# A fused attention and FFN kernel on eight cores: every engine's instruction order redone, with roundings on ScalarE and the FFN's first group on another PSUM bank

## The chip, the cores and the metric

The kernel runs on the 8 cores of one Trainium2 chip. Each core works on 4 of the 32 sequences and shares nothing with the others. The metric is the device time of one launch, in microseconds (us), of the slowest core.

## What is computed

The reference, cut to what matters (x and ctx are 32 x 64 x 512; q comes from the layer norm of x along its last axis, k and v both from ctx):

```python
x = x + xattn(layernorm(x), ctx, ctx)
x = x + ffn(layernorm(x))

def xattn(q, k, v):                       # 8 heads of 64 channels, n = 512 positions
    qh, kh, vh = Wq @ q, Wk @ k, Wv @ v   # each split into heads
    qh = softmax(qh, over channels of the head) * 64 ** -0.5
    kh = softmax(kh, over positions)
    context = kh @ vh.T                   # 64 x 64 per head
    out = Wo @ (context.T @ qh) + bo
    return out / norm(out, over channels) * g * 8

def ffn(h):                               # rows of 512
    h = layernorm(h) * gamma + beta
    h = quant_linear(h, w1, b1)           # rows of h and of w1 rounded to 8-bit steps
    h = gelu(h)
    return quant_linear(h, w3, b3)
```

## The kernel before

A core's four sequences are its blocks b = 0 to 3. The program is raw: each engine has its own list of instructions, written out by hand, and semaphores order them across engines. Each engine takes its list in order, so one waiting instruction holds all behind it. On TensorE (lines 1200 to 1339) and VectorE (lines 829 to 1015) instructions of several blocks are interleaved, one by one. SyncE (SP) issues all DMAs in one list (lines 219 to 262), and a wait in it holds the DMAs behind it. GpSimd's steps are also chained by a semaphore, `POOL_STEPS` (line 43).

For each block:

- ScalarE or VectorE rounds ctx to fp32r (`c_hi0` L648 for block 0 on VectorE, `prep_c` L428 for the others on ScalarE); the remainder, x minus rounded x, is put in the other 64 partitions (`c_lo0` L652, GpSimd's `c_lo` L294), so a product is nearly exact. The same is done for Wk (`wk_hi`, `wk_lo0`, `wk_lo1`), Wq (`wq_hi`, `wq_lo`) and for q = layernorm(x). The norm's mean and variance come from `input_stats` and `input_moments` on VectorE; the inverse root is nine small steps, `rsqrt("p0", ...)` for block 0 and one `rsqrt("p1", ...)` for blocks 1 to 3 together; `input_shift` makes the shift. Then `prep_q` (ScalarE, L433) makes rounded q, `q_n0` and `q_lo0` (VectorE, block 0) or `q_n` and `q_lo` (GpSimd) the remainder. SP copies the rounded halves to second tiles (`aux_rows`, SBUF to SBUF).
- `guard(b, 0..7)` on TensorE (L1031) computes rough logits into bank A, four for k and four for q, and `maximum(b, 0..7)` on VectorE (L683, L685) takes their maxima. `k_row` and `q_rows` (L1040, L1047) turn the maxima into rows in bank X, which ScalarE copies (L443, L447).
- `logits(b, 0..7)` (L1069 to L1073) computes the exact logits less the maxima into the banks B, and ScalarE's `exp` (L454) follows.
- `kv(b, 0..3)` (L1084) sums kh and v into bank G, `kv_copy` (L460, ScalarE) copies it, and `m_rows` (L1096) multiplies it by A, the product of Wo and Wv, which `a_products` (L1196) computes once into bank U and `a_copy` on VectorE (L639) copies. `m_sums` and `m_normalise` (L691, L701) give M.
- `attend(b, 0..3)` (L1114) multiplies by M into U, `head_sums` (L710) and `divide` (L717) on VectorE normalise by head, and three tree adds on GpSimd (`halve`, L315 to L319) add the eight heads. For block 3 only j = 0 and 1 go to GpSimd (`halve_last`, L327 to L331); j = 2 and 3 are one `tensor_reduce` each on VectorE (`heads_last`, L726), into Y.
- `square` and `squares_sum`, a further `rsqrt` (n0, n1, n23) and `normalise` (L767) are the L2 norm.

The FFN works on two groups of two blocks, g = 0 and 1. w1 and w3 (1 MB each) are loaded (L240, L253), their rows' largest values found by `weight_max` (L732), rounded by GpSimd's `weight_rows` (L339), transposed on TensorE (L1128) and copied by ScalarE (L464). Per group: `residual_transpose` (L1144) into bank X; `ffn(g, ...)` on VectorE (x1, bn, aggr, x1g, z, amax1, s1, inv1, u, amax2, s2, inv2, f); `first_round` (ScalarE, L481) or round1 and round2 (VectorE, L810); `ffn_transpose`, `transposed` (L486) and `ffn_matmul` (L1177). Group 0 uses bank B[0] for transposes and B[1] for products, group 1 G and A. `residual_bias`, `first_bias` and `first_out` (L356, L345, L350) are GpSimd's. `keep_warm` (L1187) issues products of zeros between TensorE's real ones.

`X_USERS` (line 56) is the order in which bank X is used; `x_free` makes each user wait for the one before. The scaling of g (`g_scale`, L644) waits for five loads on one semaphore, that of g and of the four rows gamma, beta, b1, b3, each one 2 KB row read by all 128 partitions (L243 to L245).

Of the kernel before, what the change touches and what calls it, by code (L numbers as in the profile page):

```python
# [74 lines left out]
def build(nc, x2, c2, ctxT, xg, wq2, wk2, wv, woT, bo, g2, gamma, beta, w1, b1, w3, b3, out):  # L75
# [14 lines left out]
    with ExitStack() as es:  # L90
# [70 lines left out]
        ffn_in, stored = sem("ffn_in"), [sem(f"stored{g}") for g in range(NG)]  # L161
        cA_in, qA_in = [sem(f"cA_in{b}") for b in range(NB)], [sem(f"qA_in{b}") for b in range(NB)]
        pool_done, const_v, const_t = sem("pool_done"), sem("const_v"), sem("const_t")
        bo_in, table_a, round_a = sem("bo_in"), sem("table_a"), sem("round_a")
# [1217 lines left out]
```

## Time and profile before

| What | Value |
|---|---|
| Median of 3 runs | 107.31 us (106.95 to 110.13) |
| The profiled execution's own time | 107.3 us |
| Its span, first to last instruction, slowest core | 105.6 us (all cores 103.0 to 105.6) |
| Busy: TensorE, VectorE, ScalarE, GpSimd | 90.0, 86.1, 45.1, 49.7 us |
| Mean granted TensorE clock of core 5 | 0.967 of full |

The span is what the trace shows; about 1.7 us of the execution's time lie around it. Busy times are shares of the whole span and mix stages with different limits. In the rows, PE is TensorE, PEld its weight load, DVE VectorE, ACT ScalarE, POOL GpSimd and SPq the queue of SyncE; a granted clock of 1.00 is 2.4 GHz and 0.50 is 1.2 GHz.

### The profile page before, as it was taken

How to read it: one execution, taken by the hardware profiler on the slowest of the kernel's cores; microseconds unless marked ns; L12 is line 12 of the kernel's file. 1: busy time of each engine (PE TensorE's matmuls, PEld its weight loads, DVE VectorE, ACT ScalarE, POOL GpSimd, SP SyncE). 2: the span in 40 equal slices, each digit the busy share in tenths (PEclk: the TensorE clock that was granted, in tenths of full speed). 3: DMA queues.
4: the chain of work that ended last, by engine and by line, in shares of the span. 5: the costliest groups of instructions: out<-in, count | busy, mean ns of one | idle time of the engine just before them, and what ended most of it. 6: DMA issues, size and time to landing. Idle time of an engine off the chain costs nothing.

```text
span 105.6 us, 1626 instructions; the slowest of 8 cores (103.0 to 105.6 us)
## 1 busy us (share of the span) xinstructions
PE 90.0 (85%) x529; PEld 56.0 (53%) x529; DVE 86.1 (82%) x231; ACT 45.1 (43%) x76; POOL 49.7 (47%) x69
## 2 busy tenths in 40 slices
PE   5964993599889999999999999998999698999920
PEld 2222750265556666687864867677974253353400
DVE  5929999967857998998999863897999999949490
ACT  4002058015958643477740467045565205055600
POOL 5897363700647548702784636090987031040040
PEclk9998599759999999999999999999999999999999
DMA  2989996988987673000000000000000000000005
GB/s 64 189 269 307 328 354 256 140 121 109 71 209 143 134 242 155 0 0 0 9 0 0 3 0 0 6 0 0 0 3 0 0 6 0 0 0 0 0 0 199
DMA packets 4250, 8.76 MB, mean 83 GB/s; under 512 B 658, under 2 KB 1170, under 8 KB 3986
## 3 DMA queue, kind: packets, MB, share of 16 engines
q1 hardware_dynamic: 4242, 8.66, 33.3%
q8 instruction: 4, 0.07, 0.3%
q14 instruction: 4, 0.03, 0.1%
HBM read 7.09 MB, written 0.52 MB: 72 GB/s over the span
## 4 chain that ended last, share of the span: by engine, by line
PE 42%; DVE 29%; DMA 17%; issue 4%; SPq 4%; ACT 1%; DVEq 0%
DMA b3B<-b 11%; PE G L1084 10%; PE U L1114 9%; DMA x_rows<-x 5%; PE A L1031 5%; PE B L1072 3%; PE B L1073 3%; PE B L1069 3%; DVE V L717 3%; PE B L1070 2%; DVE pst L665 2%; DVE am L803 2%; PE G L1096 2%; DVE Y L726 2%; DVE cin L826 2%
## 5 line engine op out<-in xcount | busy, mean ns | idle before, releaser
L1084 PE MATMUL G<-Ek,cT 128*65 128x512 f32 x32 | 16.7, 621 | 0.0
L1114 PEld LDWEIGHTS U<-Mblk,Eq 128*128 128x128 f32 x112 | 14.4, 190 | 2.7 <-DVE V L717 1.2
L1114 PE MATMUL U<-Mblk,Eq 128*128 128x130 f32 x112 | 15.0, 276 | 0.3 <-ACT Eq L454 0.3
L315 POOL TENSOR_TENSOR t<-V 128x512 f32<-128x512 f32 x6 | 7.7, 1278 | 14.9 <-DVE V L717 14.8
L1187 PE MATMUL U<-warm 128*128 128x512 bf16 x57 | 13.8, 379 | 0.2 <-DVE V L717 0.2
L454 ACT ACTIVATE Ek<-B 128x512 f32<-128x512 f32 x16 | 9.1, 594 | 9.8 <-PE B L1070 9.6
L685 DVE TENSOR_REDUCE nmq<-A 128x8 bf16<-128x512 f32 x16 | 10.6, 683 | 2.6 <-PE A L1031 2.6
L454 ACT ACTIVATE Eq<-B 128x512 f32<-128x512 f32 x16 | 9.3, 595 | 5.8 <-PE B L1073 5.7
L1031 PE MATMUL A<-wqS,qS 128*128 128x512 f32 x16 | 8.0, 528 | 3.8 <-issue 2.8
L683 DVE TENSOR_REDUCE nmk<-A 128x1 bf16<-128x512 f32 x16 | 10.6, 680 | 0.7 <-PE A L1031 0.5
L1031 PE MATMUL A<-cS,wkS 128*128 128x512 f32 x16 | 8.4, 558 | 2.7 <-DVE nmk L683 2.5
L717 DVE TENSOR_TENSOR V<-U,rs 128x512 f32<-128x512 f32 x14 | 9.6, 686 | 0.2
L1187 PEld LDWEIGHTS U<-warm 128*128 128x128 bf16 x57 | 5.3, 98 | 5.2 <-DVE V L717 0.3
L1187 PE MATMUL G<-warm 128*128 128x512 bf16 x16 | 6.7, 551 | 1.3 <-DVE magic L831 1.3
L1072 PE MATMUL B<-qS,wqS 128*128 128x512 f32 x16 | 7.4, 465 | 0.0
L1069 PE MATMUL B<-wkS,cS 128*128 128x512 f32 x16 | 7.2, 452 | 0.0
L1031 PEld LDWEIGHTS A<-wqS,qS 128*128 128x128 f32 x16 | 3.2, 203 | 6.6 <-issue 3.7
L1070 PE MATMUL B<-wkA,cA 65*128 65x512 f32 x16 | 6.6, 410 | 0.0
L1073 PE MATMUL B<-qA,wqA 72*128 72x512 f32 x16 | 6.4, 397 | 0.0
L710 DVE RECIPROCAL rs<-U 128x8 f32<-128x8 f32 x14 | 2.9, 204 | 4.3 <-PE U L1114 4.3
L1084 PEld LDWEIGHTS G<-Ek,cT 128*65 128x65 f32 x32 | 4.5, 143 | 3.4 <-issue 1.9
L1031 PEld LDWEIGHTS A<-cS,wkS 128*128 128x128 f32 x16 | 3.2, 210 | 5.7 <-DVE nmk L683 3.3
(156 smaller groups left out, 181.5 us busy)
## 6 DMA issues: line engine op xcount, KB each, us to landing
cin<-c SPq DMA_DIRECT2D x4, 256.0 KB, 7.4
x_rows<-x SPq DMA_DIRECT2D x4, 256.0 KB, 7.9
fw_raw<-w SPq DMA_DIRECT2D x1, 1024.0 KB, 10.3
x_rows<-w SPq DMA_DIRECT2D x1, 1024.0 KB, 5.6
cT<-ctxT SPq DMA_DIRECT2D x1, 520.0 KB, 8.3
cA<-cS SPq DMA_DIRECT2D x4, 128.0 KB, 5.6
qA<-qS SPq DMA_DIRECT2D x4, 128.0 KB, 4.0
xr<-xg SPq DMA_DIRECT2D x2, 256.0 KB, 13.3
```

The source lines that it names most:

```text
L454: act.activation(dst, B[n % 2][:, :], ACT.Exp).then_inc(exp_a, 1)
L683: ins = dve.tensor_reduce(nmk[:, b, n, GUARD:KK], guard_bank(i), AX, ALU.max, negate=True)
L685: ins = dve.tensor_reduce(nmq[:, b, n - 4, GUARD:KQ], guard_bank(i).rearrange("p (h d) -> p h d", h=H), AX, ALU.max, negate=True)
L717: dve.tensor_tensor(V[j // 2][:, j % 2, :, :].rearrange("p (q h) c -> p q h c", q=NP), u_buffer(b, j)[:, :].rearrange("p (q s) -> p q s", ...
L1031: pe.matmul(guard_bank(i), lhsT, rhs, start=True, stop=True).then_inc(guard_t, 1)
L1069: pe.matmul(bank, cS[b][:, cols], wkS[:, :], start=True, stop=False)
L1070: last = pe.matmul(bank, cA[b][:, cols], wkA[b % 2][:, :], start=False, stop=True)
L1072: pe.matmul(bank, wqS[:, cols], qS[b][:, :], start=True, stop=False)
L1073: last = pe.matmul(bank, wqA[:, cols], qA[b][:, :], start=False, stop=True)
L1084: last = pe.matmul(G[0:KK, :], cT[:, b, j, :], Ek[b % 2][:, j, :], start=j == 0, stop=j == NJ - 1)
L1114: last = pe.matmul(bank[:, q * UW:q * UW + MW], Eq[b][:, q, j * P:(j + 1) * P], Mblk[b % 2][:, q, :], start=True, stop=True)
L1187: pe.matmul(bank[:, 0:512], warm[:, 0:P], warm[:, :], start=True, stop=True)
```

## The change

1. **Roundings.** `c_hi0`, `wk_hi`, `wq_hi` and both `a_copy` move from VectorE to ScalarE (`prep_c(0)`, `wk_hi`, `wq_hi`, `a_copy`), each with a semaphore of its own. The memsets of `nmk` and `nmq` move from VectorE to GpSimd (steps `nmk0`, ninth, and `nmq0`, sixth), and the first `maximum` waits for them.
2. **The input norm's rsqrt** is split in three: p0 for block 0, p1 for block 1, p2 for blocks 2 and 3.
3. **Loads.** g is loaded early with a semaphore of its own. The four rows come as one tile, spread over the partitions by the host (`rowsB`, 128 x 4 x 512), in one DMA of 1 MB, for which `x1g` of group 0 and `residual_bias` wait. w1 is issued behind the copy of q(1), w3 ahead of the copies of c(3) and q(3).
4. **Bank X** serves the first FFN group's transposes and products; B[0] and B[1] are no longer used by it. Four users are added to `X_USERS`.
5. **heads_last** becomes three adds for each of j = 2 and 3.
6. **Every list** (POOL_STEPS, ScalarE, VectorE, TensorE, SP) has another order, and `keep_warm` other places and counts.

The core of the diff:

```diff
 X_USERS = [ ...
-    ("scales", 1), ("residual", 1),
+    ("scales", 1), ("residual", 1), ("ffn_in", 0), ("ffn_out", 0), ("ffn_in", 1), ("ffn_out", 1),
 ]
+P_OF = {"p0": (0, 1), "p1": (1, 2), "p2": (2, 4)}
...
-        T_BANK = B[0], G
+        T_BANK = X, G
...
# SP
             sp.dma_start(xin[0][:, :], x2[0]).then_inc(x_in[0], 16)
+            sp.dma_start(g8[:, :], g2).then_inc(g_in, 16)
             sp.dma_start(wq_raw[:, :], wq2).then_inc(wq_in, 16)
...
+            aux_rows(0, q_hi, qS, qA, qA_in)
             sp.dma_start(Aext[C:KK, 0, 0:C], bo.rearrange("(a c) -> a c", a=1)).then_inc(bo_in, 16)
-            sp.dma_start(fw_raw[0][:, :, :], w1).then_inc(w_in[0], 16)
-            aux_rows(0, q_hi, qS, qA, qA_in)
-            aux_rows(1, c_hi, cS, cA, cA_in)
-            sp.dma_start(g8[:, :], g2).then_inc(ffn_in, 16)
-            for dst, src in ((gammaB, gamma), (betaB, beta), (b1B, b1), (b3B, b3)):
-                sp.dma_start(dst[:, :], src.rearrange("(a n) -> a n", a=1).broadcast_to((P, N))).then_inc(ffn_in, 16)
-            for g in range(NG):
-                sp.dma_start(xr[g][:, :], xg[g]).then_inc(xr_in[g], 16)
-            aux_rows(1, q_hi, qS, qA, qA_in)
-            for b in range(2, NB):
-                aux_rows(b, c_hi, cS, cA, cA_in)
-                aux_rows(b, q_hi, qS, qA, qA_in)
+            aux_rows(2, c_hi, cS, cA, cA_in)
+            sp.dma_start(ffn_rows[:, :, :], rowsB).then_inc(ffn_in, 16)
+            aux_rows(1, c_hi, cS, cA, cA_in)
+            sp.dma_start(xr[1][:, :], xg[1]).then_inc(xr_in[1], 16)
+            aux_rows(1, q_hi, qS, qA, qA_in)
+            sp.dma_start(xr[0][:, :], xg[0]).then_inc(xr_in[0], 16)
+            sp.dma_start(fw_raw[0][:, :, :], w1).then_inc(w_in[0], 16)
+            aux_rows(2, q_hi, qS, qA, qA_in)
             sp.wait_ge(pool_done, pool_at(f"q_lo{NB - 1}"))
             sp.dma_start(fw_raw[1][:, :, :], w3).then_inc(w_in[1], 16)
+            aux_rows(3, c_hi, cS, cA, cA_in)
+            aux_rows(3, q_hi, qS, qA, qA_in)
...
# ScalarE
+            prep_c(0)
+            wk_hi()
             prep_c(1)
+            wq_hi()
             k_row(0)
             exp(0, 0)
+            prep_q(0)
             exp(0, 1)
-            prep_q(0)
+            a_copy(0)
+            exp(0, 2)
             prep_c(2)
...
# VectorE, the start of the new list
+            c_lo0()
             identity_copy("identb", identb)
+            wk_lo0()
+            maximum(0, 0)
+            maximum(0, 1)
             input_stats(0)
+            maximum(0, 2)
+            maximum(0, 3)
             input_moments(0)
+            rsqrt("p0", "w", "seed", "sq0", "cubic", "poly", "y0", "wy", "half", "y1")
+            input_shift("p0")
+            input_stats(1)
+            q_n0()
+            input_moments(1)
+            q_lo0()
...
+            def heads_last(j, level):
+                v, half = V[1][:, j % 2, :, :], hsum[:, j % 2, :, :]
+                if level == 4:
+                    dve.wait_ge(divide_v, NJ * (NB - 1) + j + 1)
+                    ins = dve.tensor_tensor(half[:, 0:4, :], v[:, 0:4, :], v[:, 4:8, :], ALU.add)
...
# VectorE, the tail of the new list
+            ffn(0, "z")
             normalise(2)
             normalise(3)
+            ffn(0, "amax1", "s1", "inv1")
+            ffn(1, "x1", "bn", "aggr")
+            rsqrt("r1", "w", "seed")
             ffn(1, "x1g")
+            rsqrt("r1", "sq0", "cubic", "poly", "y0", "wy")
+            ffn(0, "u")
             rsqrt("r1", "half", "y1")
             ffn(1, "z", "amax1", "s1", "inv1", "round1")
             ffn(0, "amax2", "s2", "inv2")
+            ffn(1, "u_0", "u_1", "ub_0", "ub_1", "top_0", "top_1", "amax2", "s2", "inv2", "round2")
...
# TensorE
             guard(0, 3)
+            keep_warm("start", 6)
+            k_row(0)
             a_products()
-            k_row(0)
-            keep_warm(G, 3)
             logits(0, 0)
...
             ffn_matmul(0, 0)
+            keep_warm("tail", 16)
             ffn_transpose(1, 0)
+            keep_warm("tail", 4)
             ffn_matmul(1, 0)
             ffn_transpose(0, 1)
+            keep_warm("tail", 9)
+            ffn_matmul(0, 1)
             ffn_transpose(1, 1)
+            keep_warm("tail", 4)
             ffn_matmul(1, 1)
```

The new names are used as in the code before: `prep_q(b)` and `q_n(b)` wait for their own rsqrt (p1 for block 1, p2 for 2 and 3). In the middle of VectorE's new list `weight_max(0, 0)` follows `divide(0, 0)`, with the steps of p2 between the four `weight_max(0, ...)`; `weight_max(1, 0)` follows `maximum(3, 2)`. On ScalarE `prep_q(3)` and `prep_c(3)` stand between `exp(1, 3)` and `exp(1, 4)`, and `kv_copy(1)` behind `exp(1, 5)`. On GpSimd `first_bias` comes ahead of both `residual_bias`.

## Rows read from the trace of the kernel before

Times are us from the span's start unless marked ns.

**Rows 1.** The cores: span and mean granted clock of core 5.
```profile
core 5: 105.6 us, clock 0.967
```

**Rows 2.** Busy time by stage, core 5.
```profile
core 5: us, PE busy (x) PEld busy (x) DVE busy (x) ACT busy (x) POOL busy (x), PEclk, DMA share, GB/s
...
7.00:9.50 2.50, 0.03 (x2) 0.01 (x1) 2.32 (x7) 0.37 (x1) 2.27 (x4) 1.00 1.01 332
...
19.50:24.00 4.50, 4.42 (x11) 2.35 (x11) 3.49 (x8) 0.58 (x1) 1.12 (x1) 0.62 0.95 115
...
33.80:73.50 39.70, 39.63 (x256) 28.24 (x256) 33.86 (x83) 19.28 (x35) 20.66 (x25) 1.00 0.13 38
```

**Rows 3.** The chain of waits: start, length, what.
```profile
1.72 5.44 DMA x_rows<-x
...
20.21 12.05 DMA b3B<-b
```

**Rows 4.** Timeline of VectorE, head: start, length, instruction.
```profile
8.79 0.65 DVE L683 TENSOR_REDUCE nmk<-A 128x1 bf16<-128x512 f32 x1
...
16.03 0.13 DVE L675 SCALAR_TENSOR_TENSOR nmr<-pmv,ry_p 128x1 f32<-128x1 f32 x1
...
17.86 1.62 DVE L661 TENSOR_TENSOR qS<-qn,qS 64x512 fp32r<-64x512 f32 x1
```

**Rows 5.** Timeline of TensorE, head.
```profile
5.44 1.13 PE L1031 MATMUL A<-cS,wkS 128*128 128x512 f32 x2
...
19.58 0.81 PE L1031 MATMUL A<-wqS,qS 128*128 128x512 f32 x2 [2.82 <-issue]
...
25.94 0.39 PE L1072 MATMUL B<-qS,wqS 128*128 128x512 f32 x1
```

**Rows 6.** Timeline of GpSimd: where it meets VectorE's longer instructions, and the tail.
```profile
17.67 2.95 POOL L294 TENSOR_TENSOR cS<-cin,cS 64x512 fp32r<-64x512 f32 x2 [2.59 <-ACT cS L428]
...
78.42 0.73 POOL L327 TENSOR_TENSOR t<-V 128x256 f32<-128x256 f32 x1
...
101.00 1.26 POOL L350 TENSOR_TENSOR cin<-cin,xr 128x512 f32<-128x512 f32 x1 [6.60 <-DVE cin L826]
```

**Rows 7.** DMA issues: KB each, median us from issue to landing.
```profile
fw_raw<-w SPq DMA_DIRECT2D x1, 1024.0 KB, 10.3
x_rows<-w SPq DMA_DIRECT2D x1, 1024.0 KB, 5.6
...
xr<-xg SPq DMA_DIRECT2D x2, 256.0 KB, 13.3
```

**Rows 8.** DMA throughput in 40 equal slices of the span (2.64 us each).
```profile
GB/s 64 189 269 307 328 354 256 140 121 109 71 209 143 134 242 155 0 0 0 9 0 0 3 0 0 6 0 0 0 3 0 0 6 0 0 0 0 0 0 199
```

**Rows 9.** Groups by line and shape: busy us, mean ns of one, idle before.
```profile
L726 DVE TENSOR_REDUCE Y<-V 128x64 f32<-128x512 f32 x2 | 2.0, 1042 | 0.0
...
L832 DVE MEMSET nmk<- 128x1040 bf16 x1 | 0.9, 925 | 0.2 <-issue 0.2
...
L815 DVE TENSOR_TENSOR cin<-cin,b1B 128x256 f32<-128x256 f32 x2 | 0.8, 416 | 0.0
...
L598 DVE SCALAR_TENSOR_TENSOR rt_r<-ry_r 128x1 f32<-128x1 f32 x2 | 0.3, 157 | 0.0
...
L433 ACT ACTIVATE qS<-x_rows,nmr,ry_p 128x512 fp32r<-128x512 f32 x4 | 3.2, 812 | 0.6 <-DVE nmr L675 0.6
...
L278 POOL MEMSET Mblk<- 128x520 f32 x2 | 1.1, 536 | 0.1
```

**Rows 10.** Timeline of VectorE, tail.
```profile
87.47 0.13 DVE L807 RECIPROCAL inv<-sc 128x1 f32<-128x1 f32 x1
...
95.82 0.68 DVE L803 TENSOR_REDUCE am<-cin 128x1 f32<-128x512 f32 x1
...
98.16 0.48 DVE L810 TENSOR_SCALAR cin<-cin,inv 128x512 f32<-128x512 f32 x1
```

**Rows 11.** Instructions on tile cin: shortest, median, longest ns; first and last start.
```profile
L813 DVE TENSOR_TENSOR cin<-cin,xr x2: 412/700/987, 101.6 to 102.5; 128x256 f32<-128x256 f32 x2
```

More of the change, by code:

```diff
@@ L537, in _ @@
             exp(2, 2)
+            exp(2, 3)
+            q_rows(2)
+            exp(2, 4)
             weight_copy(0, 0)
-            exp(2, 3)
-            exp(2, 4)
+            square(0)
             exp(2, 5)
-            square(0)
+            kv_copy(2)
+            k_row(3)
             exp(2, 6)
-            k_row(3)
-            kv_copy(2)
             exp(2, 7)
@@ L892, in _ @@
-            weight_max(0, 0)
-            head_sums(0, 0)
-            maximum(1, 7)
-            divide(0, 0)
-            weight_max(0, 1)
-            weight_max(0, 2)
-            weight_max(0, 3)
-            head_sums(0, 1)
-            weight_scale(0)
+            maximum(1, 5)
+            input_moments(2)
+            head_sums(0, 0)
+            input_moments(3)
+            maximum(1, 6)
+            maximum(1, 7)
+            rsqrt("p2", "w")
+            divide(0, 0)
+            rsqrt("p2", "seed")
@@ L901, in _ @@
+            weight_max(0, 0)
+            rsqrt("p2", "sq0")
+            weight_max(0, 1)
+            rsqrt("p2", "cubic", "poly", "y0")
+            head_sums(0, 1)
+            maximum(2, 0)
+            rsqrt("p2", "wy", "half", "y1")
+            input_shift("p2")
+            weight_max(0, 2)
+            divide(0, 1)
+            weight_max(0, 3)
+            weight_scale(0)
+            maximum(2, 1)
+            head_sums(0, 2)
+            maximum(2, 2)
+            g_scale()
             weight_inverse(0)
-            maximum(2, 0)
@@ L937, in _ @@
-            normalise(0)
+            weight_max(1, 3)
+            head_sums(1, 3)
+            weight_scale(1)
+            divide(1, 3)
+            rsqrt("n0", "sq0")
+            m_sums(2)
+            rsqrt("n0", "cubic", "poly")
+            m_normalise(2, 0)
+            m_normalise(2, 1)
             maximum(3, 5)
             maximum(3, 6)
-            head_sums(1, 2)
-            divide(1, 2)
-            m_sums(2)
-            m_normalise(2, 0)
-            m_normalise(2, 1)
-            head_sums(1, 3)
@@ L1248, in _ @@
             attend(0, 1)
             logits(1, 4)
+            guard(2, 0)
+            guard(2, 1)
+            kv(1, 1)
+            kv(1, 2)
+            kv(1, 3)
             logits(1, 5)
-            kv(1, 1)
+            attend(0, 2)
             guard(2, 2)
+            weight_scales(0)
             logits(1, 6)
             guard(2, 3)
-            kv(1, 2)
+            m_rows(1)
             guard(2, 4)
-            weight_scales(0)
+            k_row(2)
             guard(2, 5)
-            attend(0, 2)
+            logits(1, 7)
@@ L1285, in _ @@
+            guard(3, 4)
+            kv(2, 2)
+            k_row(3)
+            logits(2, 6)
+            kv(2, 3)
+            logits(2, 7)
+            attend(1, 3)
+            m_rows(2)
+            logits(3, 0)
+            logits(3, 1)
             guard(3, 5)
             guard(3, 6)
-            kv(2, 1)
-            kv(2, 2)
-            kv(2, 3)
-            attend(1, 2)
-            logits(2, 7)
-            m_rows(2)
-            logits(3, 0)
-            attend(1, 3)
-            logits(3, 1)
+            logits(3, 2)
```

501 lines of the change are left out of this document (237 added, 264 removed), and 12 rows, old and new, of the table POOL_STEPS.

## The prediction

> **What bounds the kernel now.** I read the cores first [rows 1]: the profiled core 5 is the slowest, 105.6 us from first to last instruction, of an execution that took 107.3 us; 1.7 us lie around the span, and the median of the three runs is 107.31, so a sum made against this execution stands for the median. Then the busy time by stage [rows 2]. Three stages have three limits. From 33.8 to 73.5 us TensorE is busy for 39.63 of 39.70 us at full clock: there it is the bound, and VectorE has 5.8 us of slack. After 73.5 it is VectorE (the tail). Before 33.8 nobody is busy all the time: it is a chain of waits, and it holds most of what an order can give back. From 7.0 to 9.5 us TensorE does next to nothing, and behind a second wait, of 2.8 us ahead of 19.58 [rows 5], its granted clock is low (0.62 of full from 19.5 to 24 [rows 2]): the half level of 1.2 GHz for much of the stretch.
>
> The chain of waits [rows 3] names the causes: VectorE waits for the first x (issued 1.72, landed 7.16) with the first row maximum queued behind it, and from 20.2 us the chain is the load of b3B, 12.05 us long, for which the scaling of g on VectorE waits. The timeline of VectorE [rows 4] dates the steps: first maximum at 8.79, though its product stood in PSUM soon after 5.44 [rows 5]; the shift of q(0) only at 16.03; q_lo0 from 17.86 to 19.48. The first guard of q follows at 19.58, the first logits of q at 25.94 [rows 5].
>
> **The change, part by part. The head.** (a) First maximum. The rounding of c(0) and Wk leaves VectorE for ScalarE, which was idle there and waits on the same landings; the first guard starts near 5.2 (5.44 now [rows 5]), behind the nine warm-up products. VectorE no longer waits for x before the maximum. New is the wait for GpSimd: nmk0 is its ninth step after 0.8 us. Eight memsets and selects of 0.1 to 0.55 (the two of Mblk took 0.54 each) and nmk0 at VectorE's price of 0.93 [rows 9] give 5.7; twice that price gives 6.6. I take 6.0, 2.8 earlier than now. Four maxima and one bn_stats at 0.65 each end at 9.3.
> (b) q(0). The nine rsqrt steps now run in one piece: nine at 0.19 (0.157 long [rows 9], plus the step between) and two small ones, so the shift is there at 11.3 instead of 16.0. But prep_q(0) is behind k_row(0) and exp(0,0) on ScalarE, and these behind the A products, which wait for Wo. Its load moves back by one issue (g is now ahead, 0.5 us). That puts logits(0,0) at 12 to 12.5, exp to 13.2, prep_q (0.81 [rows 9]) to 14.0, q_lo0 to 14.7 alone or 15.6 if it meets GpSimd's c_lo(1) as it does now [rows 4, 6]. I take 15.2 for the guard that follows, against 19.58: 4.4 gained.
> (c) From there to the first q logits now takes 6.4 us [rows 5], at the low clock. Four maxima at 0.7 with a product's latency ahead (together 3.8), q_rows 0.3, its copy on ScalarE 0.6, some 0.4 of waits: 5.1, that is 20.3, 5.6 earlier. If the clock drops there again, 6.4 remains.
> (d) From 25.94 to 33.8 is 7.9 us now, 0.7 of it idle for b3B. g now has its own load and semaphore, and the rows wait until x1g(0) some 40 us later; that wait goes. What is late next is prep_q(1), which waits for the second rsqrt. Behind the fourth q maximum (19.0) VectorE has q_sel 0.45, two maxima and a bn_stats at 0.65 and four small steps: the shift is there at 22.1, prep_q(1) at 22.9 with exp(0,5) behind it, q_n and q_lo(1) on GpSimd at 24.3. From there two more pairs of guards, attend(0,0) (its M needs the copy of kv and two normalises, 25.2) and logits(1,0), (1,1) bring guard(1,7) to 27.5. So the point where TensorE starts to be full moves from 33.8 to 28.0: the head gives 5.8 (4.0 to 6.5).
>
> **The middle.** The products are the same ones, 39.6 us. VectorE has 33.9 us of work there [rows 2] and now also the third rsqrt, nine steps at 0.16, 1.4 us: 35.3 of 39.7, still below. Followed through the new list (each product with the maximum, exp, divide or copy it waits for) TensorE stays full with two exceptions, and squeezes 0.4 us of idle out of the beginning; range 1.5 lost to 0.6 won. The first exception is w1. Its load was issued at the end of SP's first run of loads, before anything was waited for. Now it stands behind the copy of q(1), and SP is in order: it is held by q_hi(1), there at about 22.9, and with three issues of 0.4 it goes out near 24.1. w3, just as large, landed 5.6 us after its issue; w1 itself took 10.3 among other loads [rows 7]. At 5.6 it lands at 29.7 to 30, while VectorE comes to weight_max(0,0) at 28.9 (the last maximum of block 1 ends at 28.1, divide(0,0) and two small steps follow). The wait, 1.0 us, is on the path: behind it on VectorE stand the rest of the third rsqrt, head_sums(0,1) and maximum(2,0), and behind its shift prep_q(3) with exp(1,4) and kv_copy(1) on ScalarE, for which m_rows(1) waits. I take -1.0 (0 to -5.4). The second is w3, held by q_lo(3) on GpSimd (prep_q(2) at 35.4, q_lo(2) at 37.3, then one weight row, one t sum, q_n(3), c_lo(3), q_lo(3), together 4.9: 42.2) and landed at 47.8; VectorE wants it at 47.7. At nothing: VectorE's slack covers half a us of it. cA(3) and qA(3), now behind w3 on the queue, land near 49 and are wanted at 54.
>
> The five copies and two memsets taken from VectorE are 3.7 us of its work, but all in the head, where they shorten only the chain counted above.
>
> **The tail.** From x1(0) to the second normalise the work is the same but for the heads. Two reduces of 1.04 [rows 9] become six adds: 0.42 for the first of each three (ub, 256 columns [rows 9]), and, as estimates from it, 0.3 and 0.2 for 128 and 64: 0.92 for 1.04, so 0.2 gained in all if alone. They are not alone: GpSimd's t sums of block (3,1) start at 78.42 [rows 6], and the adds start by 78.7. What such a meeting costs the rows show twice: q_lo0 lasted 1.62 and ended when GpSimd's c_lo had made way, and out_0 lasted 0.99 (the other half took 0.41) beside first_out [rows 6, 11]. The reduces ran beside the same GpSimd work without growing. I take 0.8 for three meetings: net -0.6 (-1.2 to +0.2).
> The Trainium skill (SBUF — State Buffer, "Who interferes with whom") states the rule that speaks against this part: a VectorE instruction with two SBUF inputs and a GpSimd instruction that reads SBUF exclude each other for the whole instruction, and a tensor_reduce never takes part on trn2. By that rule the reduces kept would give a time 0.6 below the forecast; the trace agrees, with q_lo0 at 1.62 beside c_lo and the reduces at 1.04 beside GpSimd's t sums.
> Then the regrouping. inv1(0) comes 1.3 earlier than 87.47 [rows 10] (z(0) and amax1(0) stand ahead of x1(1) now), so the first group runs a stage ahead; its amax2, s2, inv2 (now from 95.82 [rows 10], some 1.1 us between ub_1 and the tops) fall into VectorE's idle time before u_0. Against it u(0), 0.75, now stands before z(1), and one more warm product ahead of the second group. round2 of group 1 ends 0.1 to 0.2 earlier than now (98.16 start [rows 10]). Behind it f(0) is earlier, so first_out no longer meets out_0 (0.57), and the first store is out of the queue. Tail regrouping: +0.8 (0 to 1.5). The bank change costs nothing: the first FFN group needs X free, which residual(1) gives before its input is rounded. Waiting for both hT halves (0.4) is hidden on group 0.
>
> Sum: 5.8 + 0.4 - 1.0 - 0.6 + 0.8 = 5.4 gained, 107.3 - 5.4 = **101.9 us**.
>
> **The rivals.** *VectorE becomes the bound in the middle.* For: it idles only 5.8 of 39.7, and those idle times are waits for attend products; if they don't shrink, the 1.4 of the third rsqrt comes on top: 103.3. Against: the new list moves head sums next to what they wait for.
> *The clock stays low in the head.* For: the stretch behind TensorE's wait shows it [rows 2], and after the change it still waits for cT and q_lo0 between 13 and 15. Then step (c) gives 1.3 less and (d) about 1 less: 104.2. Against: six warm products now fill the wait for the maxima.
> *w1 is late and the kernel is slower.* The x residual rows were 13.3 us under way [rows 7] in the stretch in which the new w1 is asked for. At that rate it lands at 37.5, VectorE stands for 8.6 us with the whole middle behind it, 7.6 more than counted: 109.5. It decides from a landing 11.2 us after the issue on; at w1's own 10.3 the time would be 106.6. Against: the narrow stretch (71 to 143 GB/s in the slices from 18.5 to 29 us [rows 8]) goes with the four row loads, which 128 partitions read from one 2 KB row; they are now one load of rows already spread in memory, over long before.
> *Nothing comes of it*, because TensorE's 39.6 us move but later ones stall: 107. Only the w3 wait and the adds speak for it.
>
> **How the numbers follow.** Forecast 0.60, VectorE-bound 0.17, clock 0.12, w1 late 0.07, nothing 0.04. The forecast's own range is 99.2 to 104. With the two cases near 103 to 104 and part of the late w1, the range is 99.2 to 105.8. The measurement tells 2% from no change, that is below 105.2 or above 109.5: from the forecast 0.58, VectorE 0.16, clock 0.10, together 0.84 faster; half of the late w1 is slower, 0.04; the rest, 0.12, the same.
>
> **What would show it.** First maximum near 6.0; shift of q(0) near 11.3 with prep_q ending near 14; first guard of q at 15.2 and first q logits near 20.3; granted clock near full from 9.5 to 12; TensorE full from 28 and x1(0) starting near 68; a wait of VectorE for fw_raw of about 1 us near 29; head adds longer than 0.42 where GpSimd runs; out_0 at 0.4. Wrong would be a wait for w1 above 3 us, x1(0) after 71, or a tail from x1(0) to the end that is longer than now.

## The result, and the profile after

The change made the kernel slower, by about 2%: 109.65 us (median of 4 executions) against 108.7 for the kernel before on the same chip, a ratio of 1.017 (95% interval 1.0105 to 1.0233); repeated beside the experiments it was 1.018 (1.011 to 1.0246). Forecast were 101.9 us, in a range of 99.2 to 105.8. All ratios, and all medians and spreads over cores, leave out executions in which one die was disturbed (that leaves two of six in e9 and in e16 below); the times in us beside the ratios are medians over all.

The cores first, and here it pays to read all of them. Span and granted clock of five cores of the changed kernel (the slowest was core 5 at 105.6 before [rows 1]):

```profile
core 1: 106.3 us, clock 0.968
core 2: 101.9 us, clock 1.000
core 3: 106.0 us, clock 0.968
core 4: 107.8 us, clock 0.952
...
core 7: 103.6 us, clock 1.000
```

Core 2 came to 101.9 us, near the forecast span of 100.2; core 4, which sets the time, to 107.8. Over the executions of the first group of experiments the median core stands at 104.2 us after and at 104.1 before, while the slowest of the eight is at 107.1 after and 105.2 before, in the mean. So two things went wrong: the median core gained nothing, and the spread grew.

Timeline of VectorE on core 4 (start, length, instruction, idle before it and what ended that):

```profile
6.21 1.29 DVE L698 TENSOR_REDUCE nmk<-A 128x1 bf16<-128x512 f32 x2
...
11.34 0.16 DVE L690 SCALAR_TENSOR_TENSOR nmr<-pmv,ry_p 128x1 f32<-128x1 f32 x1
...
35.23 0.69 DVE L757 TENSOR_REDUCE fw_am<-fw_raw 128x1 f32<-128x512 f32 x1 [3.66 <-DMA fw_raw<-w]
...
61.34 1.15 DVE L635 SCALAR_TENSOR_TENSOR rt_n<-rt_n 128x4 f32<-128x4 f32 x1
62.42 0.87 DVE L716 TENSOR_TENSOR Mblk<-G,rz 64x256 f32<-64x256 f32 x2
...
75.45 0.74 DVE L809 SCALAR_TENSOR_TENSOR x<-X,g,xr 128x512 f32<-128x512 f32 x1
...
82.94 0.36 DVE L776 TENSOR_TENSOR sq<-Y 128x192 f32<-128x192 f32 x1 [0.80 <-issue]
...
93.03 1.59 DVE L821 SCALAR_TENSOR_TENSOR z<-z,ry_r,ffn_rows 128x512 f32<-128x512 f32 x1
```

The first maximum (8.79 before) and the shift of q(0) (16.03 before [rows 4]) came where forecast, at 6.21 and 11.34. What follows is not: VectorE stands 3.66 us for w1, a step of four columns takes 1.15 us, and x1(0) starts at 75.45, later than the 73.5 at which the full stretch ended before [rows 2].

TensorE on core 4, the same columns:

```profile
11.65 1.17 PE L1225 MATMUL U<-wo_raw,wv_raw 64*64 64x64 f32 x16 [1.65 <-DMA wo_raw<-woT]
...
17.27 1.84 PE L1056 MATMUL A<-wqS,qS 128*128 128x512 f32 x2
...
23.16 0.39 PE L1097 MATMUL B<-qS,wqS 128*128 128x512 f32 x1
...
39.62 2.10 PE L1139 MATMUL U<-Mblk,Eq 128*128 128x130 f32 x8 [2.37 <-DVE V L732]
...
63.34 1.16 PE L1139 MATMUL U<-Mblk,Eq 128*128 128x130 f32 x8 [0.54 <-DVE Mblk L716]
```

The first guard of q is at 17.27 (19.58 before [rows 5]; forecast 15.2), the first logits of q at 23.16 (25.94; 20.3). Busy time by stretch shows the clock behind two of the waits; core 4 and core 2:

```profile
12.50:18.50 6.00, 6.00 (x15) 3.28 (x15) 3.33 (x8) 3.17 (x6) 5.45 (x9) 0.50 0.49 162
...
39.60:42.50 2.90, 2.88 (x12) 2.70 (x13) 2.49 (x5) 2.29 (x5) 2.63 (x3) 0.50 0.14 31
...
33.80:73.50 39.70, 36.79 (x230) 25.86 (x229) 31.36 (x84) 18.49 (x32) 22.31 (x26) 0.96 0.12 38
...
12.50:18.50 6.00, 5.35 (x19) 2.47 (x18) 5.69 (x14) 3.65 (x7) 5.02 (x6) 1.00 0.70 188
```

The column behind the five engines is the granted clock: 0.50, the 1.2 GHz level, on core 4 in 12.5 to 18.5, where core 2 (last line) has 1.00. TensorE had waited 1.65 us for Wo ahead of it on core 4, 1.75 and 1.83 on cores 1 and 3, the only others at 0.50 there; the five cores that waited 0 to 1.09 us for it kept full clock. What the half level costs can be read from core 5, whose `prep_q(0)` started at 14.45 us (core 4: 14.50) and whose TensorE kept full clock:

```profile
12.50:18.50 6.00, 5.89 (x33) 3.08 (x31) 4.51 (x13) 3.67 (x8) 5.54 (x8) 1.00 0.51 171
...
16.12 0.70 PE L1056 MATMUL A<-wqS,qS 128*128 128x512 f32 x2
```

Its first guard of q comes 1.15 us before core 4's, its guard(1,7) at 28.57 against 29.71.

The second stretch at 0.50 on core 4 follows the wait of 2.37. Between 33.8 and 73.5 TensorE is busy for 36.79 us (39.63 before [rows 2]).

The chain of waits of core 4, where transfers have taken the place of the load of b3B [rows 3]:

```profile
4.09 7.43 DMA wo_raw<-woT
...
25.42 0.47 SPq L227
25.93 0.59 SPq L256
26.57 8.64 DMA fw_raw<-w
...
39.62 2.10 PE U L1139 x8
```

and the page's list of DMA issues (KB each, us to landing):

```profile
fw_raw<-w SPq DMA_DIRECT2D x1, 1024.0 KB, 8.6
x_rows<-w SPq DMA_DIRECT2D x1, 1024.0 KB, 6.2
```

w1 was issued at 26.57, not at 24.1, and took 8.6 us, not 5.6 (10.3 among other loads before [rows 7]). Over the eight cores w1 was issued at 24.1 to 26.7 and took 5.5 to 8.6 us. w3 was costed at nothing; on seven of the eight cores it is waited for, as on core 1 (the tile of w3 goes by the name x_rows in the rows):

```profile
53.80 0.69 DVE L757 TENSOR_REDUCE fw_am<-x_rows 128x1 f32<-128x512 f32 x1 [1.78 <-DMA x_rows<-w]
```

Where the time went, in us, as the mean over the eight cores of the profiled executions (guard(1,7), x1(0) and x1(1) are starts; before, no core waits for either weight):

| | guard(1,7) | wait w1 | wait w3 | x1(0) | x1(1) | end |
|---|---|---|---|---|---|---|
| before | 31.9 | 0 | 0 | 72.0 | 83.9 | 104.1 |
| after | 28.6 | 1.8 | 1.5 | 72.4 | 85.3 | 104.8 |

The head gains 3.3, the stretch from guard(1,7) to x1(0) gives 3.7 back, the tail is 0.3 longer.

### The profile page after: what moved, and what is told of

It reads as the page before. It is cut to its first block, busy times and chain, and to the rows that moved or that the text cites. A ratio compares the mean times of both kernels' runs of the same rounds, so it can differ in the third digit from the quotient of the medians.

```text
span 107.8 us, 1644 instructions; the slowest of 8 cores (101.9 to 107.8 us)
## 1 busy us (share of the span) xinstructions
PE 93.1 (86%) x532; PEld 57.6 (53%) x535; DVE 81.2 (75%) x238; ACT 47.4 (44%) x81; POOL 52.9 (49%) x71
## 4 chain that ended last, share of the span: by engine, by line
PE 34%; DVE 25%; DMA 15%; POOL 11%; issue 5%; SPq 4%; ACT 2%; POOLq 1%; DVEq 0%
PE U L1139 8%; DMA fw_raw<-w 8%; PE G L1109 7%; DMA wo_raw<-woT 7%; PE A L1056 4%; POOL x_rows L346 3%; PE B L1094 3%; POOL t L322 2%; PE B L1095 2%; DVE cin L853 2%; DVE z L821 2%; DVE V L732 2%; DVE fw_am L757 2%; DVE nmk L698 2%; POOL t L334 1%
## 5 line engine op out<-in xcount | busy, mean ns | idle before, releaser
L1139 PE MATMUL U<-Mblk,Eq 128*128 128x130 f32 x112 | 16.1, 289 | 3.5 <-DVE V L732 2.9
L1139 PEld LDWEIGHTS U<-Mblk,Eq 128*128 128x128 f32 x112 | 15.0, 200 | 6.4 <-DVE V L732 3.3
L309 POOL TENSOR_SCALAR qn<-x_rows,ry_p,nmr 64x512 f32<-64x512 f32 x3 | 2.3, 778 | 16.3 <-DVE nmr L690 11.4
L1094 PE MATMUL B<-wkS,cS 128*128 128x512 f32 x16 | 8.7, 546 | 0.0
L1216 PE MATMUL G<-warm 128*128 128x512 bf16 x19 | 7.2, 527 | 1.3 <-DVE magic L858 1.3
L1097 PE MATMUL B<-qS,wqS 128*128 128x512 f32 x16 | 8.2, 512 | 0.0
L1056 PE MATMUL A<-cS,wkS 128*128 128x512 f32 x16 | 7.6, 503 | 0.6 <-DVE nmk L698 0.3
L1095 PE MATMUL B<-wkA,cA 65*128 65x512 f32 x16 | 7.1, 441 | 0.0
L352 POOL TENSOR_TENSOR cin<-cin,ffn_rows 128x512 f32<-128x512 f32 x1 | 1.3, 1272 | 10.0 <-DVE cin L853 10.0
```

What stands on the lines that cost most here:

```text
L1056: pe.matmul(guard_bank(i), lhsT, rhs, start=True, stop=True).then_inc(guard_t, 1)
L1094: pe.matmul(bank, cS[b][:, cols], wkS[:, :], start=True, stop=False)
L1095: last = pe.matmul(bank, cA[b][:, cols], wkA[b % 2][:, :], start=False, stop=True)
L1097: pe.matmul(bank, wqS[:, cols], qS[b][:, :], start=True, stop=False)
L1139: last = pe.matmul(bank[:, q * UW:q * UW + MW], Eq[b][:, q, j * P:(j + 1) * P], Mblk[b % 2][:, q, :], start=True, stop=True)
L1216: pe.matmul(bank[:, 0:512], warm[:, 0:P], warm[:, :], start=True, stop=True)
```

## The experiments

All are edits of the changed kernel, in five groups, each with its own executions of the kernel before: e0 to e3, e4 to e7, e8 to e11, e12 to e15, and e16 with e17. Ratios are to the kernel before of the same group. One kernel can differ by a point of the ratio between groups (e10 and e17 are the same and came to 0.978 and 0.968), so smaller steps are compared within a group, and with the profiles.

**The control, and w1 alone.** e0 is the changed kernel unaltered. e1 moves one line:

```
             sp.dma_start(cin[3][:, :], c2[3]).then_inc(c_in[3], 16)
+            sp.dma_start(fw_raw[0][:, :, :], w1).then_inc(w_in[0], 16)
...
             sp.dma_start(xr[0][:, :], xg[0]).then_inc(xr_in[0], 16)
-            sp.dma_start(fw_raw[0][:, :, :], w1).then_inc(w_in[0], 16)
```

> The changed kernel itself, as a control beside the others on one chip. Every theory: a ratio to the kernel before of 1.01 to 1.02, with VectorE waiting for fw_raw on most cores and a granted clock near one half between 12.5 and 18.5 us on some of them.

> The load of w1 goes back to the end of SP's first run of loads. Theory W (the late w1 ate the gain of the head): VectorE's wait of 0.5 to 3.7 us for fw_raw is gone on every core, the x1 step of group 0 starts 1.5 to 3.5 us earlier than in the control, and the time falls by 2 to 3.5 us. Theory C (the half clock of the head on some cores is the cause): the wait goes, but the slowest cores are still those with the half clock, and the time falls by no more than 1 us. Against both: w1's megabyte goes ahead of the copies of q(0) and c(1), and those land later by up to 3 us, which would give nothing or a loss.

Measured: e0 109.0 us, 1.018 (1.011 to 1.0246). e1 107.93, 1.008 (1.0037 to 1.0125): no core waits for w1, but w3 is now waited for on all eight, 0.65 to 2.73. Cores at full clock end at 101.9 to 103.8, the three that were at 0.50, 0.50 and 0.72 in 12.5 to 18.5 at 105.4 to 106.5. The late w1 is worth about a point of the ratio, not the whole loss.

**Warm products against the half level.** e2 puts eight of them into TensorE's wait for Wo; e3 does so with w1 early.

```
             k_row(0)
+            keep_warm("start", 8)
             a_products()
```

> Eight more warm-up products stand between k_row(0) and the A products, where TensorE waits for Wo. Theory C: no core shows a granted clock near one half between 12.5 and 18.5 us, the first q guard comes at about 15.6 on every core (18.3 on the control's slowest), and the time falls by 2 to 3 us. Theory W: the clock comes back but the cores that gain 2 us in the head only come sooner to the wait for w1, so the time falls by 0.5 us at most.

> Both edits. If the two losses are independent, the time falls by 4 to 5.5 us against the control, to a ratio of 0.97 to 0.98 to the kernel before, with x1 of group 0 near 69 us on every core. If either theory alone is right, this is no better than that theory's own edit.

Measured: in e2 every core has clock 1.00 from 12.5 to 18.5 us, and the kernel is slower, 110.38 us, 1.033 (1.0239 to 1.0416). e3: 108.06, 1.008 (1.0016 to 1.0139), the same as e1. The half level went, and the time did not follow. The profiles of e0 and e2 show why nothing was won: the A products, now behind the eight, start at 12.3 in the mean over the cores instead of 11.1, and guard(1,7) at 28.5 instead of 28.4. Why e2 lost a further 1.5% is open (its waits for w1 are 1.3 to 3.6, 2.3 in the mean against 1.8 in e0).

**w3 too.** e4 is e1 with SP's wait ahead of w3 eased:

```
-            sp.wait_ge(pool_done, pool_at(f"q_lo{NB - 1}"))
+            sp.wait_ge(pool_done, pool_at(f"q_n{NB - 1}"))
+            sp.wait_ge(q_hi[NB - 1], 1)
```

> On top of e1: SP's wait ahead of w3 asks for q_n(3) and the rounded q(3), the last readers of the tile that w3 overwrites, instead of q_lo(3), which comes 2.6 us later on GpSimd. Theory W3 (the landing of w3 is the second wait of VectorE, 1.0 to 2.9 us a core, mean 1.6): the waits for x_rows end at 0 to 0.5 us on most cores, x1 of group 0 comes about 1.3 us earlier in the mean over cores than in e1 (71.5), the time falls by 1 us or more. Rival G (GpSimd's chain of weight rows and t sums sets the end of the middle): the wait goes and x1 moves by less than 0.4 us.

Measured: 105.71 us, 0.985 (0.9779 to 0.9925), no wait for either weight on any core. The sign of the change turned on two issues. e8 is the same kernel again, e15 has only this edit, with w1 late:

> The same kernel as with both FFN loads early (load of w1 right after c(3), load of w3 held only by q_n(3) and the high part of q(3)), as the base of the three beside it. Theory (two late FFN loads are the larger part of the loss): again near 0.985 of before, no wait of VectorE for either weight on any core, slowest core 102 to 104.5 us, cores at full clock at 101.7 to 102.0.

> The changed kernel with only SP's wait before w3 eased (q_n(3) and the high part of q(3) instead of q_lo(3)), w1 left late: the missing corner of the two loads. Theory (the two waits stand one behind the other on VectorE and add): w1's wait as in the changed kernel (0.5 to 3.7, mean 1.8), w3's near 0 to 0.5, x1(0) 71.0 to 71.5 in the mean, the ratio 1.00 to 1.007. Rival (the late w1 delays the q(3) that w3's issue waits for, so w3 is late all the same): w3's wait stays above 1 on most cores and the ratio at 1.01 to 1.02.

Measured: e8 106.12, 0.987 (0.9812 to 0.9924). e15 108.0, 1.005 (0.9979 to 1.0117), w3's wait gone on all cores, w1's 1.1 to 3.9. From 1.018, w1 alone gives 1.0 point, w3 alone 1.3, both 3.1. That both together give more than the sum of 2.3 isn't shown: the intervals reach 0.4 to 0.7 to each side, and these runs are from different groups. Each edit removes its own wait and leaves the other, so the two losses are separate.

**Roundings of W3, and the tail.** e5 is e1 with the four roundings of W3 on GpSimd ahead of its sums of block 2 and the inverse right behind the scales; e6 is e1 with the tail's order altered; e7 is all of e3 to e6.

```
             halve(1, 1, 3)
+            weight_rows(1, 0)
+            weight_rows(1, 1)
+            weight_rows(1, 2)
+            weight_rows(1, 3)
             halve(2, 0, 1)
...
-            first_bias()
             residual_bias(0)
             residual_bias(1)
+            first_bias()
...
-            ffn(0, "u")
             rsqrt("r1", "half", "y1")
-            ffn(1, "z", "amax1", "s1", "inv1", "round1")
+            ffn(1, "z")
+            ffn(0, "u")
+            ffn(1, "amax1", "s1", "inv1", "round1")
```

> On top of e1: the inverse of w3's scales right behind the scales on VectorE, and the four weight rows of w3 ahead of the t sums of block 2, where GpSimd stands idle for 4.5 us. Theory G: the weight rows leave GpSimd's last chain (64 to 78 us), x1(0) to x1(1) goes from 12.9 back to 11.9 us or less, and the time falls by about 1 us; x1(0) moves little. Rival W3: the distance x1(0) to x1(1) stays, as VectorE's own 11.1 us of work there and its meetings with GpSimd set it.

> On top of e1, in the tail only: u of group 0 behind z of group 1 on VectorE, and both residual_bias ahead of first_bias on GpSimd, as in the kernel before. Theory T (first_bias, started by the early u, meets z of group 1: 1.59 instead of 0.75 us): z is back at 0.75, and the distance from x1(1) to the end goes from 19.5 to 18.7 us. Rival: the meeting moves to x1g or another instruction with two inputs, and the distance stays within 0.3 us.

> All edits so far: w1 early, eight warm products ahead of the A products, w3 early, the weight rows, the tail. If the costs add: head gate closed (no clock near one half), x1(0) near 70 in the mean, end near 101 in the mean and 103 on the slowest core, a time of 104.5 to 105.5, ratio 0.97 to 0.98. If VectorE or GpSimd takes up what is freed: no better than e1 by more than 1 us.

Measured: e5 107.34, 0.9995 (0.9946 to 1.0045), 0.9 points below e1 of another group; but x1(0) to x1(1), expected at 11.9, took 12.8 instead of 12.9. e6 109.09, 1.016 (1.0065 to 1.0248), worse than e1: z(1) is back at 0.75 and 0.6 is won behind x1(1), but x1(0) to x1(1) took 14.0 instead of 12.9, because residual_bias, now first on GpSimd, meets squares_last(0), which takes 1.47 instead of 0.36. The alteration of the tail was wrong. e7 104.86, 0.981 (0.9771 to 0.9842). On both loads early, e11 repeats the roundings:

> Both FFN loads early, and the four roundings of W3 on GpSimd ahead of its sums of block 2, where GpSimd idles 4.1 us at 51 to 55, with the inverse of the scales right behind the scales. Theory (GpSimd's chain from x1(0) to squares_last(0), without a gap, sets the wait of 0.8 there): the last sum on GpSimd 1 us or more earlier, the wait of VectorE ahead of squares_last(0) gone, the time 0.3 to 0.8 below the control. Rival (the roundings now meet the VectorE steps around m_normalise(2) and delay M): TensorE's wait at 57 longer than 0.56 and the time the same as the control or above.

Measured: 104.79, 0.9755 (0.9702 to 0.9808) against 0.987 for e8 beside it. The two intervals just miss each other, but the profile shows no gain on the path: x1(0) to x1(1) took 12.82 in e11 and 12.88 in e8, on every core within 0.02, and over the executions the median core is only 0.35 us earlier. The wait of 0.80 ahead of squares_last(0) is gone as expected, with GpSimd's last sum 0.6 us earlier (core 2) where 1 was expected; in its place VectorE's own instructions grew, since GpSimd's sums now meet them. VectorE of core 2 in e11:

```profile
72.05 0.96 DVE L814 SCALAR_TENSOR_TENSOR z<-x,fmv,ffn_rows 128x512 f32<-128x512 f32 x1
...
74.69 0.92 DVE L739 TENSOR_TENSOR hsum<-V 128x256 f32<-128x256 f32 x1
```

In e8 they took 0.72 and 0.42, and the add behind, now 0.42, took 0.29: 0.87 given back for 0.80.

**The small step that meets GpSimd.** Timeline of core 1 in e8, VectorE, GpSimd (POOL) and TensorE; the second row is a step of four columns:

```profile
55.10 0.16 DVE L634 TENSOR_TENSOR rt_n<-rt_n,n 128x4 f32<-128x4 f32 x1
55.30 1.15 DVE L636 SCALAR_TENSOR_TENSOR rt_n<-rt_n 128x4 f32<-128x4 f32 x1
56.37 0.87 DVE L717 TENSOR_TENSOR Mblk<-G,rz 64x256 f32<-64x256 f32 x2
...
55.14 1.29 POOL L323 TENSOR_TENSOR t<-V 128x512 f32<-128x512 f32 x1 [4.12 <-DVE V L733]
...
57.29 1.16 PE L1140 MATMUL U<-Mblk,Eq 128*128 128x130 f32 x8 [0.55 <-DVE Mblk L717]
```

The step starts 0.16 behind GpSimd's add (last line but one) and ends when that ends; both normalises of M wait behind it, and TensorE 0.55 us for them. On core 4 of the changed kernel it is the row at 61.34. e10 moves two lines:

```
-            rsqrt("n0", "cubic", "poly")
             m_normalise(2, 0)
             m_normalise(2, 1)
             maximum(3, 5)
             maximum(3, 6)
+            rsqrt("n0", "cubic", "poly")
```

> Both FFN loads early, and the two steps cubic and poly of the rsqrt of n0 behind maximum(3,5) and (3,6) instead of ahead of m_normalise(2,0). Theory (such a small step with two SBUF inputs, 1.16 beside GpSimd's 1.29 us add at 55.1, holds up both m_normalise(2) by 1.0 and costs TensorE 0.56 at 57): the step back at 0.15 to 0.2, m_normalise(2,0) starting within 0.3 of m_sums(2), the TensorE wait ahead of attend(2,0) below 0.2, x1(0) 0.4 to 0.6 earlier (69.3 to 68.8 on cores at full clock), the end the same amount earlier. Rival (VectorE is the bound there, so the slack is given back): TensorE's later wait at 69.6 grows from 0.56 by as much and x1(0) stays at 69.3. Rival 2: the adds meet another GpSimd step and last as long there, without harm to M.

Measured: 105.17, 0.978 (0.9722 to 0.9841); the interval overlaps e8's, but the cores agree: on the fastest of each x1(0) is at 68.5 instead of 69.4 and the span 101.0 instead of 101.7, and over the executions the median core is at 101.45 instead of 102.15. VectorE of core 5 in e10:

```profile
55.14 0.88 DVE L717 TENSOR_TENSOR Mblk<-G,rz 64x256 f32<-64x256 f32 x2
...
57.37 0.37 DVE L634 TENSOR_TENSOR rt_n<-rt_n,n 128x4 f32<-128x4 f32 x1
57.77 0.16 DVE L636 SCALAR_TENSOR_TENSOR rt_n<-rt_n 128x4 f32<-128x4 f32 x1
```

M comes 1.2 us earlier and TensorE has no wait there. The later one, 0.55 for a divide ahead of the attend at 68.7, is neither larger nor gone. The kernel before had such a meeting too, without harm: its core 5 has a step of the same size at 68.54 that took 1.13 beside a GpSimd sum, in the stretch in which TensorE never idled.

The Trainium skill (SBUF — State Buffer, "Who interferes with whom") states that a VectorE instruction with two SBUF inputs and a GpSimd instruction that reads SBUF shut each other out for the whole instruction. The trace agrees: the step waits out the rest of the other's 1.29 us and takes 1.15 us, where it takes 0.16 alone.

**Head sums as reduces.** e9 is e8 with one reduce for each three adds:

```
-                    ins = dve.tensor_tensor(half[:, 0:4, :], v[:, 0:4, :], v[:, 4:8, :], ALU.add)
...
+                dve.tensor_reduce(Y[NG - 1][:, j, 1, :], V[1][:, j % 2, :, :].rearrange("p h c -> p c h"), AX,
+                                  ALU.add).then_inc(heads_v[j - POOL_BLOCKS], 3)
```

> Both FFN loads early, and the head sums of (3,2) and (3,3) as one reduce each again, the second issued before squares_last(0). The prediction's step (adds cost 0.6 more than the reduces, through meetings with GpSimd): two reduces of 1.04 for 1.84 of adds, but 0.5 of the adds stand behind squares_last(0), which waits 0.8 for GpSimd's last sum, and GpSimd's sums of 0.59 and 0.65 beside the adds go back to 0.46 and less: squares_last(0) and with it x1(1) 0.4 to 0.7 earlier after x1(0), the time 0.4 to 0.7 below the control. Rival (only busy time counts): x1(1) 0.2 later after x1(0), the time 0.2 above the control. Rival 2 (the tail's chain swallows it): x1(1) earlier, the end not.

Measured: 105.79, 0.973 (0.9654 to 0.9808). GpSimd on core 2, first e8 with the adds beside it, then e9:

```profile
74.41 0.59 POOL L339 TENSOR_TENSOR Y<-t 128x64 f32<-128x64 f32 x1
...
75.89 0.65 POOL L337 TENSOR_TENSOR t<-t 128x128 f32<-128x128 f32 x1
```

```profile
74.18 0.32 POOL L339 TENSOR_TENSOR Y<-t 128x64 f32<-128x64 f32 x1
...
75.38 0.46 POOL L337 TENSOR_TENSOR t<-t 128x128 f32<-128x128 f32 x1
```

Here it is GpSimd that waits, 0.46 us in these two, with squares_last(0) behind it; the adds themselves took 0.42, 0.29 and 0.21 and grew by nothing (in e11, where GpSimd is earlier, they do). x1(0) to x1(1) took 12.6 on every core instead of 12.9: the adds cost 0.3 us.

**Roundings back on VectorE.** e14 is e8 with c(0), Wk and Wq rounded there again and off ScalarE's list, the rest of the new order kept:

```
+            dve.tensor_copy(cS[0][:, :], cin[0][:, :]).then_inc(c_hi[0], 1)
             c_lo0()
+            dve.tensor_copy(wkS[:, :], wk_raw[:, :]).then_inc(wk_hi_a, 1)
...
             maximum(0, 1)
+            dve.wait_ge(wq_in, 16)
+            dve.tensor_copy(wqS[:, :], wq_raw[:, :]).then_inc(wq_hi_a, 1)
```

> Both FFN loads early, and the roundings of c(0), Wk and Wq on VectorE again (c(0), its low part, Wk ahead of the maxima, Wq behind the second), the rest of the new order kept. The prediction credits the first maximum (8.8 to 6.2) to the rounding leaving VectorE and to the maxima no longer standing behind the statistics of x. If the order did it: first maximum within 0.4 of 6.2, shift of q(0) near 11.9 (three roundings of 0.3 to 0.6 and the start), first guard of q and x1(0) at most 0.5 later than the control. If the move to ScalarE did it: first maximum 1 us or more later, first guard of q over 17 on cores at full clock, x1(0) 1 us or more later, time 1 % above the control's 0.985.

Measured: 106.64, 0.984 (0.9747 to 0.9932), the same as e8 within the intervals. In the profiled executions the first maximum is at 7.3 in the mean (e8 6.6, before 8.3), the shift of q(0) at 14.9 (12.4, 15.7), the first guard of q at 17.4 (15.7), the fastest core at 102.4 (101.7). VectorE of core 2:

```profile
9.89 0.43 DVE L867 CAST wqS<-wq_raw 128x512 fp32r<-128x512 f32 x1 [1.41 <-DMA wq_raw<-wq]
...
14.09 1.14 DVE L642 SCALAR_TENSOR_TENSOR ry_p<-rt_p,ry_p 128x1 f32<-128x1 f32 x1
15.27 0.16 DVE L688 SCALAR_TENSOR_TENSOR nmr<-pmv,ry_p 128x1 f32<-128x1 f32 x1
```

So the first maximum is moved mostly by the order (8.3 to 7.3), and the move to ScalarE adds 0.7; for the shift it is the other way (15.7 to 14.9 by the order, 12.4 with the move), since VectorE, in order, waits 1.41 for Wq's landing, and here the step at 14.09 takes 1.14 beside GpSimd's remainder of c(1) (13.94, 1.27 long). How much of that is due to where Wq's rounding was put wasn't separated.

**All repairs together, and what the spread is.** e12: both loads early, reduces, the two rsqrt steps behind the maxima, W3's roundings early. e13: the same with the eight warm products.

> Together: both FFN loads early, head sums as reduces, cubic and poly behind the two maxima, the roundings of W3 ahead of GpSimd's sums of block 2. If the three repairs of the middle and tail are independent: 0.7 (port) + 0.4 (reduces) + 0.4 (rows) below the two early loads, cores at full clock at 100.2 to 100.6, the ratio 0.965 to 0.975. If rows and reduces mend the same wait ahead of squares_last(0), only 1.1: full-clock cores at 100.7 to 100.9, and if the rounding of W3 keeps the meeting alive that the port edit removes, 101.3 and more, no better than the port edit alone.

> The same with eight warm products between k_row(0) and a_products(), where TensorE waits for Wo. Theory (the slowest core of an execution is one with TensorE at the half level in 12.5 to 18.5, behind a wait for Wo): no core at 0.50 to 0.72 in that stretch in the profiled run, the slowest core within 1.5 us of the median core (without the products 1.5 to 2.5), the time 0.5 to 1.2 below the run beside it; full-clock cores up to 0.2 later. Rival (the products only delay the A products where Wo is there in time, and the spread has other causes): median core 0.3 to 0.5 later, the time the same or above.

Measured: e12 105.76, 0.9705 (0.9583 to 0.9827), fastest core of the profile 101.2; e13 105.08, 0.966 (0.9554 to 0.9771), no core below full clock in 12.5 to 18.5 (one at 0.51 in e12). The two don't differ within their intervals. And in e13 two cores still stand at 103.2 and 103.6 where the others are at 101.5 to 102.6. The chain of waits of the later one, core 1:

```profile
1.72 8.11 DMA x_rows<-x
...
12.27 1.73 PE G L1198 x8
14.00 0.89 PE U L1207 x16
...
18.58 0.48 PE A L1038
```

There it is x(0) that lands at 9.83 (7.16 before [rows 3]) and pushes all behind it, with the eight products on the chain for 1.73 us. On the other, core 0, TensorE waits 1.61 us for Wo behind the eight products and keeps full clock. On both it is a first load that lands late; that the spread of all executions comes from these loads is argued from such cores and not shown.

e12 came near the third branch of its expectation: W3's roundings, four of 0.85 without a gap, meet other steps of the two rsqrt (y0 of n0 and cubic of n1, 0.63 and 0.62 instead of 0.16), x1(0) to x1(1) took 12.84 and not the 12.6 of e9, and the fastest core did not pass e10's 101.0. e16 is e12 without them, e17 is e10 again:

> Both FFN loads early, cubic and poly behind the two maxima, head sums as reduces; the roundings of W3 where the change has them. If the two are separate losses (0.7 in the middle, 0.3 ahead of x1(1)): fastest cores at 100.4 to 100.7 us against 101.0 for the port edit alone, x1(0) to x1(1) 12.6 instead of 12.9. If they overlap: 101.0, as the run beside it.

> The port edit with both FFN loads early once more, as the base for the run beside it: cores at full clock without a wait at 101.0, ratio near 0.978, TensorE's wait ahead of attend(2,0) absent, cubic and poly at 0.15 to 0.4.

Measured: e16 105.4 us, 0.964 (0.9548 to 0.9733), fastest core 100.7, x1(0) to x1(1) 12.6. e17 103.84 us, 0.968 (0.9635 to 0.9721), fastest core 101.0, 12.9. Over the executions the median core is at 101.0 in e16 and 101.5 in e17. The two ratios don't differ within their intervals; that these are two separate losses, 0.7 and 0.3 us, rests on the cores. With them mended the new order beats the kernel before by 3 to 4%.

## Why the prediction was wrong

Of its signs of being wrong two came, a wait for w1 above 3 us (3.66) and x1(0) after 71 (75.45), and the third barely (x1(0) to the end 32.4 instead of 32.1 in the mean). By its own steps, on core 4, against the span of 100.2 it forecast (7.6 us too little):

1. **Head, first maximum and shift:** right, 6.21 for 6.0 and 11.34 for 11.3. prep_q(0) ran from 13.34 on core 2 (13.2 forecast), but from 14.50 to 15.3 on core 4 for "end 14".
2. **Head, guards and logits of q:** right on the cores that kept the clock and had their loads early (core 2: 15.59 and 20.74 for 15.2 and 20.3; guard(1,7) 27.35 for 27.5), 2.2 too early for core 4 (29.71). The A products themselves came about when (b) had them, at 11.36 in the mean (10.87 on core 5 before, and half a us for one more load ahead). But the chain ahead of them had become faster, and the idle time of TensorE that this leaves, 1.65 to 1.83 us on three cores, stood in no row of the sum, nor did the half level behind it. By core 5 the half level is 1.1 of the 2.2. That was the clock rival, at 0.12, priced at 104.2; a chance for one core was given where any one of eight is enough. And 33.8 was core 5's own start, one of the latest: the mean core had guard(1,7) at 31.9, so the head's mean gain is 3.3, not 5.8.
3. **w1, "-1.0":** the mechanism was right, the size was not. Issue at 26.57 for 24.1 (with the head's own delay in it) and 8.6 us to landing (6.9 in the mean) for 5.6 gave 3.66 on core 4 and 1.8 in the mean, 2.7 too little on the core that counts. The price of 5.6 was that of w3, at another place in the kernel; the bound, 5.4, held what came. The waiting also cost clock: 2.37 us of TensorE's idle time, then 2.9 us at 0.50, in which, as an estimate, 1.45 us are lost. The rival of the late w1 asked for a landing of 11.2 us for a slower kernel; with the other losses beside it 8.6 was enough.
4. **w3, "at nothing":** wrong, 1.1 to 2.9 us on seven cores (none on core 4, where w1 had delayed VectorE more), worth about 1.3 points by e15. It was issued at 42.9 or later for 42.2 and took 6.2 to 8.2 us for 5.6. A landing forecast 0.1 behind its use is not at nothing when either can move by a us or more.
5. **The middle, "TensorE stays full with two exceptions":** wrong. Two more waits stand ahead of x1(0) (0.54 and 0.24 on core 4, 0.8 in all, found on the other cores too), and the first is the meeting with GpSimd. Such meetings were counted for q_lo0, the head sums and out_0, but not in the middle, where in the new order GpSimd's block sum runs beside the rsqrt of n0, which stands ahead of M. e10 shows it to be 0.7 us of the time. The VectorE-bound rival, 103.3, named the place without this cause.
6. **Heads, "net -0.6":** sign right, size halved (e9: 0.3), and the loser another: the adds did not grow, GpSimd's sums did. The time that the prediction gave with the reduces kept, 0.6 less, was 0.3 less.
7. **Tail regrouping, "+0.8":** x1(1) to the end went from 20.2 to 19.5 in the mean, 0.7 shorter, and out_0 fell to 0.41 (core 4, at 104.66) as forecast. But x1(0) to x1(1) went from 11.9 to 12.9: 0.3 of it is the heads, and the rest came with z(0), now ahead of the two normalises, and amax1(0), now ahead of x1(1) (z(0) stood ahead of x1(1) before as well). It moved work across the mark that was read; in all, nothing. Beside first_bias z(1) now takes 1.59, another meeting that wasn't counted.

2.2 (step 2), 2.7 and 1.45 (step 3) and 0.8 (step 5) make 7.15 of the 7.45 by which x1(0) was late, 75.45 for 68; the tail adds 0.15. Steps 3 and 4 share a fault: each load was given one landing time, though the same profile had 5.6, 10.3 and 13.3 for loads of 256 to 1024 KB.

Open: why warm products alone (e2) made it slower, how many of the first loads' late landings the new order of issues itself causes, and the wait of 0.55 us for a divide near 69.

## What to carry to other kernels

A load moved behind a wait needs slack for its slowest landing, and for the slowest core: e4 gained 3 points by issuing two loads earlier, for which VectorE had waited 0.5 to 3.7 us each. When an order is rewritten, list for each VectorE instruction with two SBUF inputs what GpSimd runs beside it, the short ones too: one ahead of a critical step cost 0.7 us here. A wait that an edit removes may come back as longer instructions (e11), so read the distance between two marks and not the wait. Where eight cores run and the slowest counts, compare median with median core and then the spread, not one profiled core with another.

## What had not been expected of the hardware

A 128x4 step took 1.15 us instead of 0.16 beside a GpSimd add of 1.29, with the same tile as both its inputs. The same first load (x, 256 KB, issued at 1.72) landed after 5.44 us on one core [rows 3] and 8.11 on another (e13). In the changed kernel TensorE fell to the half level on the three cores that had waited 1.65 to 1.83 us for Wo, and on none of the five that waited 1.09 or less; but the length of that wait alone doesn't decide, since in e12 a core that waited 1.90 kept 1.00 from 12.5 to 18.5, and in e11 one that waited 1.38 fell to 0.50.
